# First layer of a four-layer image network: units reordered, relative rows and first maxima moved into the unit steps, keys awaited by group

## The chip, the core and the metric

The kernel runs on one core of a Trainium2 chip. A core has a matrix engine (TensorE, PE), a vector engine (VectorE, DVE), an activation engine (ScalarE, ACT), a general engine (GpSimd, POOL), a queue engine (SyncE, SP) and 16 DMA engines. The engines run their own instruction lists and meet at semaphores. The metric is the device time of one execution in microseconds (us). Three runs of the kernel before gave a median of 1070.3 us (1069.14 to 1074.38).

## What is computed

The input is one image of 32 x 32 positions with 384 channels. Four layers are added to it in turn, each behind a group normalisation:

```python
x = x + L0(gn(x))   # attention, 12 heads of 32, with pooled q, k, v and relative positions
x = x + L1(gn(x))   # router over 4 experts, top 2
x = x + L2(gn(x))   # attention with relative positions, no pooling
x = x + L3(gn(x))   # plain attention
```

The first layer, on which most of the change lies, is

```python
qkv = x @ w_qkv.T + b_qkv                     # q, k, v: 12 heads x 1024 positions x 32
q = layer_norm(dwconv3x3(q, w_pool_q), g_q, b_q)   # k and v likewise
attn = einsum('bqc,bkc->bqk', q * scale, k)
rel_h = einsum('bhwc,hkc->bhwk', r_q, Rh)     # one value for each query and key row
rel_w = einsum('bhwc,wkc->bhwk', r_q, Rw)     # one for each query and key column
attn = softmax(attn + rel_h[..., None] + rel_w[..., None, :])
o = attn @ v + q
return o @ w_proj.T + b_proj
```

## The kernel before, in words

Channels lie on the 128 partitions, so the 384 channels are three groups of four heads. All waits are written out by hand: each engine has its own list of instructions with the semaphores that it awaits, in the order of the code, and no scheduler moves them. SP and POOL also issue the copies between buffers, each from a queue that it works through in order.

**The pooled units.** q, k and v of the first layer are nine *units* (kind, group). `POOL_UNITS` orders them value, key, query. Step `u` of `pooled_qkv` holds, on PE: eight transposes if unit u-2 is a value unit; the projection of unit u+1 (`proj`, 18 matmuls into banks 0 and 1); the averages of the squares of unit u-1 (`average`); two of the nine taps of the 3x3 filter of unit u (`wproj`); and, once VectorE has done the other seven taps (`conved`), the matmul that subtracts the mean (`center`). VectorE does in step u seven taps of unit u (one at L1185, six at L1187), the low half of unit u-2 (`low`, L1156), and `post` of unit u-1 (L1169), which awaits ScalarE's reciprocal deviation (`Ln` at L927, `Exp` at L930). ScalarE also pads, shifts (L939) and writes the high half (L948). A number is kept as two half-precision parts, high and low.

**Relative rows.** Behind the nine units, `relative` computes 16 tiles of 12 matmuls from the queries and a table (`rel_tab`), eight for columns (kind 0, which reads the queries at every 32nd element) and eight for rows (kind 1, which reads runs of 32). ScalarE writes the high half of a tile (L1003), VectorE the low half (L1284). Then 16 copies (`place_rel`, L327) of 192 KB each bring them to the operands `qa` and `qb`.

**First maxima.** A block is 512 queries of one group, so there are six blocks of eight key tiles. Before the scores of a block PE computes 32 *maximum tiles* of it and VectorE reduces each to a maximum (L1203); the last of them releases `negmax` (L1295), on which the rows that are subtracted from the scores depend. In blocks 1 to 5 the maxima run beside the scores of the block ahead. Those of block 0 have no such cover.

**Attention.** For each key tile t of block b PE does the scores of four heads, ScalarE takes the exponential, PE multiplies with the values (`weigh`) and, for key tiles that POOL does not add up, adds up the row sums (`total`). POOL adds `ADDED` key tiles of a block and `ADDED_LAST` of the last block (L462). `SPREAD` gives the places of the maximum tiles between the four heads' scores, and `between` the place of `weigh`.

The first layer awaits all keys (`placed0`, `placed1` at three units each) and all one-hot rows before its first maximum tile. The one-hot rows (`onehots`, 24 copies of 128 or 130 KB) are loaded at the start, since the keys' operands `ka` and `kb` are used for nothing else.

## Time and profile before

| what | value |
|---|---|
| median of three runs | 1070.3 us |
| the profiled execution | 1074.73 us, its span 1072.9 us |
| PE busy | 937.9 us, 87% of the span |
| VectorE busy | 701.7 us, 65% |
| ScalarE, POOL busy | 464.5 us and 491.5 us |
| mean granted TensorE clock | 0.911 |
| chain that ended last | PE 63%, DVE 21%, DMA 4%, issue 4%, ACT 3% |

The shares are averages over stages with different limits: on the whole PE is the busiest engine, but in the stretch from 130 to 215 us of the span PE's digits fall and the granted clock drops, and it is in that stretch that most of the change lies. Full clock is written as 1.00 (2.4 GHz) and half as 0.50 (1.2 GHz). All times of the trace are counted from the start of the span.

### The profile page before, as it was taken

Reading aid. Unit: us, or ns where it says so; the run is one execution under the profiler, and the core shown is the slowest. Engines: PE = TensorE matmul, PEld = TensorE weight load, DVE = VectorE, ACT = ScalarE, POOL = GpSimd, SP = SyncE. Lnnn points to the kernel's source line nnn. Section 1 sums busy time; section 2 is a strip of 40 time slices with the busy share of each in tenths; the row PEclk is TensorE's granted clock in tenths of the full one; section 3 lists DMA queues with packets and bytes.
Section 4 is the critical chain, followed back from the end, with each engine's and each line's share of the span. In section 5 each row is a group of like instructions: output and inputs, shape, how many; then the busy total and the mean of one; then the engine's idle time right before and its main releaser. Section 6 shows DMA issues by size and latency. Waiting matters only on the chain.

```text
span 1072.9 us, 11953 instructions
## 1 busy us (share of the span) xinstructions
PE 937.9 (87%) x4798; PEld 366.3 (34%) x4798; DVE 701.7 (65%) x989; ACT 464.5 (43%) x493; POOL 491.5 (46%) x193
## 2 busy tenths in 40 slices
PE   3999771899999998897884899999997989999987
PEld 2444350133333324633451333333234432222212
DVE  4989862876666865314673876666826797777753
ACT  2455570055555560120450155555542205656570
POOL 0001211078888970000221088888960316877782
PEclk9999956599999999678786899999997998999999
DMA  9102239000000004000366000000002420000011
GB/s 256 29 1 49 68 84 116 1 1 1 11 12 11 11 11 150 1 0 0 89 83 124 8 1 9 4 11 11 11 14 86 113 65 1 8 8 8 11 21 60
DMA packets 33171, 41.84 MB, mean 39 GB/s; under 512 B 9600, under 2 KB 24272, under 8 KB 33116
## 3 DMA queue, kind: packets, MB, share of 16 engines
q1 hardware_dynamic: 29788, 33.21, 12.9%
q0 software_dynamic: 3328, 7.87, 4.1%
q8 instruction: 38, 0.62, 0.2%
q14 instruction: 17, 0.14, 0.0%
HBM read 14.79 MB, written 1.57 MB: 15 GB/s over the span
## 4 chain that ended last, share of the span: by engine, by line
PE 63%; DVE 21%; DMA 4%; issue 4%; ACT 3%; SPq 3%; POOL 1%; POOLq 0%; DVEq 0%; ACTq 0%
PE banks L490 63%; DVE negmax_half L1203 9%; DVE probs L1187 4%; SPq L320 3%; DMA ka<-stage 2%; DVE xn_o L1306 2%; POOL probs L462 1%; DVE xn_o L1327 1%; DMA qa<-mrow 1%; DVE values L1261 1%; DMA qa<-rinv 1%; DMA x<-in_x 1%; DVE stats L1344 1%; DVE xn_o L1117 1%; DVE x L1350 0%
## 5 line engine op out<-in xcount | busy, mean ns | idle before, releaser
L1203 DVE TENSOR_REDUCE negmax_half<-banks 128x1 f32<-128x512 f32 x576 | 377.3, 688 | 179.7 <-PE banks L490 177.4
L462 POOL TENSOR_TENSOR probs<-probs,arena 128x2048 f32<-128x2048 f32 x52 | 236.8, 4554 | 149.6 <-ACT arena L1022 143.6
L490 PE MATMUL banks<-ka,qa 96*128 96x512 f16 x576 | 231.3, 405 | 55.2 <-issue 22.0
L490 PE MATMUL banks<-qa,ka 97*128 97x512 f16 x576 | 207.5, 387 | 3.9 <-ACT probs L1022 2.7
L1022 ACT ACTIVATE arena<-banks 128x1024 f32<-128x1024 f32 x136 | 137.8, 1024 | 95.6 <-PE banks L490 93.4
L490 PE MATMUL banks<-qb,kb 128*128 128x512 f16 x384 | 147.6, 384 | 0.0
L462 POOL TENSOR_TENSOR probs<-probs,stage 128x2048 f32<-128x2048 f32 x26 | 118.9, 4572 | 17.5 <-ACT stage L1022 14.3
L490 PEld LDWEIGHTS banks<-ka,qa 96*128 96x128 f16 x576 | 56.2, 98 | 202.9 <-DVE negmax_half L1203 126.6
L490 PE MATMUL banks<-xn_o,arena 128*128 128x512 f16 x378 | 94.4, 408 | 14.7 <-DVE xn_o L1117 13.9
L490 PEld LDWEIGHTS banks<-qa,ka 97*128 97x128 f16 x576 | 55.0, 99 | 136.0 <-ACT arena L1022 34.4
L1022 ACT ACTIVATE stage<-banks 128x1024 f32<-128x1024 f32 x64 | 65.1, 1024 | 42.8 <-PE banks L490 39.7
L320 POOL DMA_DIRECT2D kb<-stage x24 | 13.0, 547 | 136.7 <-DVE stage L1156 110.4
L490 PE MATMUL banks<-arena,values 128*32 128x512 f32 x544 | 72.4, 604 | 1.1 <-ACT arena L1022 1.1
L462 POOL TENSOR_TENSOR probs<-probs,qfull 128x2048 f32<-128x2048 f32 x14 | 63.7, 4549 | 12.0 <-ACT qfull L1022 10.5
L320 POOL DMA_DIRECT2D qb<-qfull x12 | 6.4, 537 | 126.3 <-DVE qfull L1227 126.3
L490 PEld LDWEIGHTS banks<-xn_o,arena 128*128 128x128 f16 x378 | 38.8, 104 | 66.0 <-DVE xn_o L1117 15.0
L1022 ACT ACTIVATE probs<-banks 128x1024 f32<-128x1024 f32 x36 | 36.9, 1025 | 50.1 <-PE banks L490 50.1
L1327 DVE TENSOR_TENSOR xn_o<-xn_o,qa 128x512 f32<-128x512 f32 x15 | 39.5, 2661 | 26.3 <-DMA qa<-rinv 26.3
L490 PEld LDWEIGHTS banks<-qb,kb 128*128 128x128 f16 x384 | 38.1, 99 | 36.0 <-issue 1.6
L1014 ACT ACTIVATE mrow<-banks 128x512 f16<-128x512 f32 x18 | 10.7, 592 | 87.7 <-PE banks L490 87.7
L490 PE MATMUL banks<-xn_o,wproj 128*128 128x512 f32 x108 | 47.1, 595 | 1.2 <-DVE xn_o L1306 1.2
L1022 ACT ACTIVATE qfull<-banks 128x1024 f32<-128x1024 f32 x36 | 36.6, 1024 | 21.0 <-PE banks L490 20.9
(171 smaller groups left out, 1100.3 us busy)
## 6 DMA issues: line engine op xcount, KB each, us to landing
qa<-rinv SPq DMA_DIRECT2D x15, 256.0 KB
probs<-in_wqkv SPq DMA_DIRECT2D x6, 576.0 KB, 5.8
ka<-stage SPq DMA_DIRECT2D x48, 64.0 KB, 2.0
qa<-in_wqkv SPq DMA_DIRECT2D x3, 576.0 KB, 9.3
wproj<-in_wproj SPq DMA_DIRECT2D x3, 576.0 KB, 4.0
ka<-in_onehot SPq DMA_DIRECT2D x12, 130.0 KB
x<-in_x SPq DMA_DIRECT2D x3, 512.0 KB, 4.2
kb<-in_onehot SPq DMA_DIRECT2D x12, 128.0 KB
```

The source lines that it names most:

```text
L320: queue.dma_start(to, own).then_inc(L[l][("placed", "low_placed")[a] + str(n % 2)], 16)
L462: nc.gpsimd.tensor_tensor(prob(l, b, 0), prob(l, b, 0), prob(l, b, t), ALU.add)\
L490: return nc.tensor.matmul(o, lhs, rhs, start=start, stop=stop, skip_group_check=True)
L1014: nc.scalar.activation(mrow[:, :], banks[:, 5, :], ACT.Copy).then_inc(lay["rows_read"], 1)
L1022: nc.scalar.activation(prob(l, b, t)[:, 2 * p:2 * p + 2, :], banks[:, 2 * p:2 * p + 2, :], ACT.Exp).then_inc(lay["probs_ready"], 1)
L1117: nc.vector.tensor_tensor(xn16[:, 1, a, half(c)], xfull[:, a, half(c)], xn16[:, 0, a, half(c)], ALU.subtract).then_inc(xn_lo, 1)
L1187: ins = nc.vector.scalar_tensor_tensor(acc, src, w, acc, ALU.mult, ALU.add)
L1203: nc.vector.tensor_reduce(negmax_half[:, n // 2, n % 2:n % 2 + 1], banks[:, 6 + n % 2, :], AX.X, ALU.max, negate=True).then_inc(lay["max_r ...
L1261: nc.vector.scalar_tensor_tensor(values[:, :, k, :], banks[:, n % 6, 0:C].rearrange("p (g n) -> p g n", g=CH), 1 / WUP, vbias[:, :].rearra ...
L1306: nc.vector.tensor_tensor(o[:, b, :], o[:, b, :], q[:, b, :], ALU.add).then_inc(lay["o_ready"], 1)
L1327: nc.vector.tensor_tensor(o[:, b, :], o[:, b, :], inverse_rows(b), ALU.mult).then_inc(scaled, 1)
L1344: return nc.vector.bn_stats(stats[:, n % CH, n // CH, :], x[:, n % CH, half(n // CH)])
```

## The change

Five things are changed.

1. `POOL_UNITS` is query, value, key, so the queries are ready three units earlier than any key, and the value units' transposes stand in steps 5 to 7 instead of 2 to 4.
2. The 16 relative tiles are done in steps 4 to 7 of the units, four a step, in banks 0 and 1. PE has them between the taps and `center`; the third and fourth tile of a step await VectorE's low half of the first and second. VectorE has the low halves of step u-1 between the taps of step u. A projection awaits that the four tiles before it were read. The halves of queries and relative rows lie in `ka` and `kb`, so the one-hot rows can be loaded only when these were copied out: they come in three parts ahead of the keys of their group.
3. Kind 0 is written to PSUM with every fourth element of a run (16 bytes apart), so that both reads are contiguous and the halves are written in runs of four. This holds for the third layer too, which shares the code.
4. The first block's maxima use banks 0 and 1; eight are done behind the last `center`, ahead of the last unit's `post`, four more ahead of its low half, and 20 where all 32 were. They await the first group of keys only; later groups are awaited by the block that reads them.
5. In the last layer `weigh` and the totals of the block ahead are done before the first scores of a block instead of among them, the maximum tiles are spread one by one (`SPREAD`), and POOL adds three key tiles of the last block instead of four.

```diff
-ADDED_LAST = 4
+ADDED_LAST = {0: 4, 2: 4, 3: 3}
...
+        def rel_src(kind, bank):
+
+            src = banks[:, bank, 0:C]
+            if kind == 0:
+                return src.rearrange("p (g n s) -> p g n s", s=4, g=CH)
+            return src.rearrange("p (s g n) -> p s g n", s=4, g=CH)
...
-        POOL_UNITS = [(t, g) for t in (2, 1, 0) for g in range(CH)]
+        POOL_UNITS = [(t, g) for t in (0, 2, 1) for g in range(CH)]
+        REL_STEP, REL_PER_STEP = CH + 1, 4
+        FIRST_MAXIMA = 8
...
             load_rel(0, 0)
-            onehots()
-            for n, (t, g) in enumerate(POOL_UNITS[CH:]):
+            for n, (t, g) in enumerate(PLACED_UNITS):
+                if n == CH:
+                    for kind in range(2):
+                        sp.wait_ge(L[0]["rel_hi"], (kind + 1) * SIDE // 4)
+                        place_rel(sp, 0, kind, 0)
+                        if kind == 0:
+                            sp.wait_ge(L[0]["rel_placed"], 16 * GH)
+                            sp.wait_ge(L[0]["rel_low_placed"], 16 * GH)
+                    onehots(0)
...
                 place_high(0, t, g, n)
-            sp.wait_ge(L[0]["taps_read"], len(POOL_UNITS))
             load_proj(0, 0)
-            place_rel_high(0)
...
                     if u + 1 < units:
+                        if rel_tiles(u - 1):
+                            pe.wait_ge(lay["prep_read"], rel_tiles(u - 1)[-1] + 1)
                         proj(u + 1)
...
+                    if u == units:
+                        first_maxima_pass(range(FIRST_MAXIMA, MAX_TILES))
...
                     last.then_inc(lay["taps_read"], 1)
+                    for n in rel_tiles(u):
+                        if n == 0:
+                            pe.wait_ge(lay["table_lo"], 1)
+                            pe.wait_ge(lay["lo"], CH)
+                        if n % REL_PER_STEP < 2 and u + 1 < units:
+                            pe.wait_ge(lay["padded"], NHALF * (u + 2))
+                        elif n % REL_PER_STEP >= 2:
+                            pe.wait_ge(lay["prep_read"], n - 1)
+                        relative_tile(0, n, n % 2)
                     pe.wait_ge(lay["conved"], u + 1)
...
+                    if u == units - 1:
+                        pe.wait_ge(lay["rel_placed"], 16 * 2 * GH)
+                        group_ready(0, 0)
+                        first_maxima_pass(range(FIRST_MAXIMA))
...
-                          False: {0: (0, (0, 0, 0, 0), 0), 2: (0, (0, 2, 0, 0), 0), 4: (0, (0, 2, 0, 1), 1),
-                                  6: (1, (0, 2, 1, 1), 1)}}
+                          False: {0: (0, (0, 0, 0, 0), 0), 2: (0, (0, 2, 0, 0), 0), 4: (0, (1, 1, 1, 0), 1),
+                                  6: (0, (1, 1, 1, 1), 2)}}
...
-                        if t == 0 and b == BLOCKS - 1:
+                        if t == 0 and (b == BLOCKS - 1 or not rel):
                             between(b, t)
...
+                            if 1 <= tap <= len(rel_tiles(u - 1)):
+                                r = rel_tiles(u - 1)[tap - 1]
+                                relative_low(0, r, r % 2)
...
+                    if u == units + 1:
+                        for n in range(FIRST_MAXIMA, FIRST_MAXIMA + GH):
+                            maximum(0, 0, n)
                     if u >= 2:
                         low(u - 2)
+                    if u == units:
+                        for n in range(FIRST_MAXIMA):
+                            maximum(0, 0, n)
                     if 1 <= u <= units:
                         post(u - 1)
```

On PE, from the `center` of one unit to the averages of the next step. Before, with no transposes (units 4 to 7):

```order
L490 MATMUL banks<-qb,wproj 128x512 [waits l0_scaled,l0_padded]
L490 MATMUL banks<-qb,wproj 128x512 x3
L490 MATMUL banks<-probs,center 128x512 [waits l0_conved]
L490 MATMUL banks<-probs,center 128x512
L490 MATMUL banks<-xn_o,arena 128x512 [waits l0_padded]
L490 MATMUL banks<-xn_o,arena 128x512 x17
L490 MATMUL banks<-probs,average 128x512 [waits l0_logged,l0_squared]
```

Now, at the end of step 4 and the start of step 5 (`rel_tab` names the relative tiles, `ident` the transposes of a value unit):

```order
L544 MATMUL banks<-ka,rel_tab 128x96 x2
L544 MATMUL banks<-kb,rel_tab 128x96
L544 MATMUL banks<-ka,rel_tab 128x96
L544 MATMUL banks<-probs,center 128x512 [waits l0_conved]
L544 MATMUL banks<-probs,center 128x512
L597 MATMUL banks<-ident,arena 128x128 [waits l0_logged,l0_f_ready]
L597 MATMUL banks<-ident,arena 128x128 x7
L544 MATMUL banks<-xn_o,arena 128x512 [waits w_lo,l0_padded,l0_prep_read]
L544 MATMUL banks<-xn_o,arena 128x512 x17
L544 MATMUL banks<-probs,average 128x512 [waits l0_vt_read,l0_squared]
```

The tiles stand between taps and `center`, and the projection has a wait on VectorE's reads (`prep_read`) that it did not have.

On VectorE, one step. Before:

```order
L1185 TENSOR_SCALAR probs<-qa,params 128x1024 [waits l0_centered,l0_padded]
L1187 SCALAR_TENSOR_TENSOR probs<-qa,params,probs 128x1024 [waits dve_chain] x6
L1156 TENSOR_TENSOR stage<-arena,stage 128x1024 [waits l0_hi]
L1169 SCALAR_TENSOR_TENSOR arena<-banks,kgb,probs 128x1024 [waits l0_lo,l0_rstd]
L1185 TENSOR_SCALAR probs<-qb,params 128x1024 [waits l0_centered,l0_padded]
```

Now, step 5 (L1286 and L1288 are the taps, L1393 the low half of a relative tile, L1270 `post`):

```order
L1286 TENSOR_SCALAR probs<-kb,params 128x1024 [waits l0_centered,l0_padded]
L1288 SCALAR_TENSOR_TENSOR probs<-kb,params,probs 128x1024 [waits dve_chain]
L1393 TENSOR_TENSOR kb<-banks,ka 128x96x4 [waits l0_rel_hi,dve_chain]
L1288 SCALAR_TENSOR_TENSOR probs<-kb,params,probs 128x1024
L1393 TENSOR_TENSOR kb<-banks,ka 128x96x4 [waits l0_rel_hi,dve_chain]
L1288 SCALAR_TENSOR_TENSOR probs<-kb,params,probs 128x1024
L1393 TENSOR_TENSOR kb<-banks,ka 128x96x4 [waits l0_rel_hi,dve_chain]
L1288 SCALAR_TENSOR_TENSOR probs<-kb,params,probs 128x1024
L1393 TENSOR_TENSOR kb<-banks,ka 128x96x4 [waits l0_rel_hi,dve_chain]
L1288 SCALAR_TENSOR_TENSOR probs<-kb,params,probs 128x1024
L1288 SCALAR_TENSOR_TENSOR probs<-kb,params,probs 128x1024 [waits dve_chain]
L1270 SCALAR_TENSOR_TENSOR arena<-banks,params,probs 128x1024 [waits l0_vt_full,l0_rstd]
```

Four low halves of the step ahead stand behind the second to fifth tap, and `post` still ends the step.

On SP, the copies of the relative rows (L355) and what follows them now, ahead of the first group's keys (L348 copies them); before, the one-hot rows were ahead of everything and the relative rows behind the last query:

```order
L355 DMA qa<-ka 32x6x512 [waits l0_rel_hi]
L355 DMA qa<-ka 32x6x512 x3
L355 DMA qa<-ka 32x6x512 [waits l0_rel_hi,l0_rel_low_placed,l0_rel_placed]
L355 DMA qa<-ka 32x6x512 x3
L394 DMA ka<-in_onehot 65x1024
L396 DMA kb<-in_onehot 64x1024
```

Behind the second half of the relative rows come eight one-hot copies (L394 and L396 in turn), and behind these the eight copies of the keys.

## Rows read from the trace of the kernel before

**Rows 1.** Chain that ended last, first layer: start us, us, what.

```profile
51.84 0.87 PE banks L543 x8
...
118.96 0.75 DVE probs L1185
...
141.51 21.83 PE banks L490 x192
163.34 22.02 issue
...
208.28 0.20 DVE negmax L1295
```

**Rows 2.** Windows: length, busy by engine (instructions), PEclk, DMA share, GB/s.

```profile
75.00:130.00 55.00, 51.38 (x161) 22.75 (x159) 51.79 (x44) 30.75 (x33) 7.97 (x14) 1.00 0.22 53
163.40:185.40 22.00, 0.04 (x1) 0.07 (x2) 1.55 (x4) 0.47 (x1) 2.72 (x5) 0.61 1.00 122
185.40:208.50 23.10, 19.09 (x32) 3.17 (x32) 20.84 (x33) 0.00 (x0) 0.00 (x0) 0.50 0.00 0
```

**Rows 3.** Timeline, one pooled step: start us, us, engine, line, instruction.

```profile
97.31 4.05 PE L490 MATMUL banks<-xn_o,arena 128*128 128x512 f16 x18
101.19 1.88 PE L490 MATMUL banks<-probs,average 128*128 128x512 f32 x4
102.91 3.60 PE L490 MATMUL banks<-qa,wproj 128*128 128x512 f32 x8
103.11 1.11 ACT L927 ACTIVATE probs<-banks,eps_col 128x1024 f32<-128x1024 f32 x1 [1.03 <-PE banks L490]
104.26 1.06 ACT L930 ACTIVATE probs<-probs 128x1024 f32<-128x1024 f32 x1
105.33 1.22 DVE L1156 TENSOR_TENSOR stage<-arena,stage 128x1024 f16<-128x1024 f32 x1
106.34 1.88 PE L490 MATMUL banks<-probs,center 128*128 128x512 f32 x4
106.65 1.28 DVE L1169 SCALAR_TENSOR_TENSOR arena<-banks,kgb,probs 128x1024 f32<-128x1024 f32 x1
107.85 0.74 DVE L1185 TENSOR_SCALAR probs<-qb,params 128x1024 f32<-128x1024 f32 x1
107.97 1.15 ACT L939 ACTIVATE arena<-arena,kgb 128x1024 f32<-128x1024 f32 x1 [2.65 <-DVE arena L1169]
108.63 7.89 DVE L1187 SCALAR_TENSOR_TENSOR probs<-qb,params,probs 128x1024 f32<-128x1024 f32 x6
```

**Rows 4.** Windows of `rel_tab`'s instructions alone, third layer (kind 0 twice, kind 1).

```profile
528.60:529.80 1.20, 1.20 (x8) 0.85 (x9) 0.00 (x0) 0.00 (x0) 1.00 0.47 141
532.00:544.00 12.00, 12.00 (x76) 9.03 (x74) 0.00 (x0) 0.00 (x0) 0.50 0.15 40
548.50:550.10 1.60, 1.60 (x36) 1.55 (x36) 0.00 (x0) 0.00 (x0) 1.00 1.16 136
```

**Rows 5.** Groups by form, 141 to 165 us: count, busy us, mean ns, idle before.

```profile
L1284 DVE TENSOR_TENSOR probs<-banks,probs 128x384 f16<-128x384 f32 x8 | 15.3, 1911 | 4.7 <-ACT probs L1003 4.2
...
L1284 DVE TENSOR_TENSOR xn_o<-banks,xn_o 128x384 f16<-128x384 f32 x8 | 4.0, 563 | 0.0
```

**Rows 6.** Windows, while the one-hot rows are loaded.

```profile
16.00:20.00 4.00, 0.91 (x5) 0.82 (x4) 1.67 (x3) 2.16 (x3) 0.00 (x0) 1.00 1.08 193
```

**Rows 7.** Timeline, third layer: first copy of relative rows, first maximum tile.

```profile
546.55 2.65 SPq L327 DMA_DIRECT2D qa<-probs  x4
...
576.92 0.58 PE L490 MATMUL banks<-ka,qa 96*128 96x512 f16 x1 [16.36 <-DMA ka<-stage]
```

**Rows 8.** Chain that ended last, last layer, one key tile.

```profile
956.80 1.72 PE banks L490 x10
...
958.54 1.35 DVE negmax_half L1203 x2
```

**Rows 9.** Timeline, last layer: the last row sums.

```profile
1052.93 1.07 PE L490 MATMUL banks<-probs,ones 128*32 128x512 f32 x8 [2.36 <-POOL probs L462]
```

More of the change, by code:

```diff
@@ L276, in build, with values_before, rel_tiles, bank_of_maximum @@
         block = ctx.enter_context(nc.Block())
-        POOL_UNITS = [(t, g) for t in (2, 1, 0) for g in range(CH)]
+        POOL_UNITS = [(t, g) for t in (0, 2, 1) for g in range(CH)]
+        PLACED_UNITS = [unit for unit in POOL_UNITS if unit[0] != 2]
+        def values_before(u):
+            return sum(t == 2 for t, _ in POOL_UNITS[:u])
+        REL_STEP, REL_PER_STEP = CH + 1, 4
+        FIRST_MAXIMA = 8
+        def rel_tiles(step):
+            first = REL_PER_STEP * (step - REL_STEP)
+            return range(first, first + REL_PER_STEP) if 0 <= first < REL_TILES else range(0)
+        def bank_of_maximum(l, b, n):
+            return n % 2 if l == 0 and b == 0 else 6 + n % 2
         PLAIN_UNITS = {2: [(t, g) for t in (0, 1) for g in range(CH)],
@@ L300, in half_of @@
         def half_of(l, t, g, n, a):
-            return q16[l][:, a, g, :] if t == 0 and l != 3 else stage[:, n % 2, a, :]
+            return q16[l][a][:, g, :] if t == 0 and l != 3 else stage[:, n % 2, a, :]
         def placements(l, t, a):
@@ L642, in plain_qkv, with relative_tile @@
                         maxima(n, a)
+            def relative_tile(l, m, bank):
+                kind, i = m // (SIDE // 4), m % (SIDE // 4)
+                for p in range(4):
+                    pos = 4 * i + p
+                    o = banks[:, bank, p * CH * SIDE:(p + 1) * CH * SIDE].rearrange("p (g s) -> p g s", g=CH)
+                    if kind == 0:
+                        o = rel_src(kind, bank)[:, :, :, p]
+                    for a, b in PRODUCTS:
+                        q = q16[l][b].rearrange("p g (h w) -> p g h w", w=SIDE)
+                        q = q[:, :, :, pos] if kind == 0 else q[:, :, pos, :]
+                        last = mm(o, rel_tab[:, a, kind, GH * (SIDE - 1 - pos):GH * (2 * SIDE - 1 - pos)], q,
+                                  (a, b) == PRODUCTS[0], (a, b) == PRODUCTS[-1])
+                last.then_inc(L[l]["prep_full"], 1)
             def relative(l):
@@ L673, in attention @@
                 rel = l != 3
-                for i in range(2):
-                    pe.wait_ge(lay[f"placed{i}"], 16 * PLACES * CH)
+                if l:
+                    for i in range(2):
+                        pe.wait_ge(lay[f"placed{i}"], 16 * PLACES * CH)
                 if rel:
@@ L763, in attention @@
                             pe.wait_ge(lay["rows_placed"], 16 * b + 16)
+                        if t == 0 and b % NHALF == 0:
+                            low_group_ready(l, b // NHALF)
                         tiles = maxima(b, t)
@@ L856, in _ @@
             pooled_qkv()
-            relative(0)
             attention(0)
@@ L963, in pooled_qkv @@
                         deviation(u - 1)
+                        for n in rel_tiles(u):
+                            relative_high(0, n, n % 2)
                         shift(u - 1)
@@ L1018, in weights @@
                     act.wait_ge(lay["scores_ready"], 2 * KT * b + 2 * t + p + 1)
+                    if l == 0 and (b, t, p) == (0, GH - 1, 0):
+                        for i in range(2):
+                            act.wait_ge(lay[f"placed{i}"], 16 * PLACES * CH)
+                            act.wait_ge(lay[f"low_placed{i}"], 16 * LOW_PLACES * CH)
                     before = ring_at(b, t) - len(ring_slots[l])
@@ L1057, in _ @@
             pooled_qkv()
-            relative(0)
             attention(0)
@@ L1309, in attention @@
                 if l == 0:
-                    dve.wait_ge(lay["vt_read"], CH)
-                    for n in range(MAX_TILES):
-                        maximum(lay, 0, n)
+                    for n in range(FIRST_MAXIMA + GH, MAX_TILES):
+                        maximum(0, 0, n)
                 else:
@@ L1416, in _ @@
             pooled_qkv()
-            relative(0)
             attention(0)
```

216 lines of the change are left out of this document (121 added, 95 removed).

## The prediction

> **What bounds the kernel now.** I read the chain of waits of the first layer first, then the windows of the stretches that it names. The last unit's taps begin on VectorE at 118.96 us. At 141.51 the chain enters the relative tiles on PE (21.83 us), then 22.02 us that no engine explains, then the first maxima until `negmax` at 208.28 [rows 1]. The window of the unexplained stretch explains it: the DMA engines are busy all the time (share 1.00) at 122 GB/s, with every engine idle. They carry the 16 copies of relative rows. After that VectorE is busy in 20.84 of 23.10 us with 32 maxima, and PE at half clock is no limit [rows 2]. So 89.3 us lie between the last unit's taps and `negmax` (208.28 - 118.96), in three stages with three limits: PE, DMA, VectorE. The units themselves run at a step of 11.11 us (118.96 - 107.85), in which VectorE has 0.74 + 7.89 us of taps, 1.22 of low half and 1.28 of `post`, hence no gap. PE needs 3.88 for a projection, 1.72 for the averages, 3.43 for the taps (start to start) and about 1.9 for `center`, some 10.75 in all [rows 1, 3].
>
> **The change, part by part.** I take T5 to T8 as the starts of VectorE's taps of units 5 to 8.
>
> *Transposes moved.* In steps 2 to 4 PE needed 10.75 + 0.87 = 11.62 a step, 0.51 above VectorE's step; without the transposes three steps save 1.5 [rows 1, 3]. Before, T5 was 118.96 - 3 x 11.11 = 85.6; now it is 84.1.
>
> *Relative tiles.* A matmul of kind 0 takes 1.20 us / 8 = 0.15 at full clock and 12.00 / 76 = 0.158 at half; it doesn't follow the clock, so its strided read limits it. Kind 1 takes 1.60 / 36 = 0.044 [rows 4]. A tile of 12 is then 1.85 and 0.53. The writes 16 bytes apart aren't shown: below, no cost since the read is slower anyway; above, twice the time. I take no cost, the value of the nearest row. The low half took 1.91 us for kind 0 (every element 64 bytes from the next) and 0.56 for kind 1 (runs of 32) [rows 5]; runs of four lie between, and I take 0.6, since few separate places are left to write. The Trainium skill (SBUF — State Buffer, "Door 1: The DMA port swizzle") gives 16-byte lines that need at least two hits each for full bandwidth; runs of four halves are four hits. The two rows agree with that.
>
> *The steps get longer.* The cost isn't the work but its order: VectorE's second and fourth subtraction now lie in PE's way to the average that `post` awaits. Step 5, from T5, when PE has done tiles 0 and 1: two taps and a subtraction, 2.65; tile 2 to 4.5; tile 3 to 6.35; `center` to 8.25; transposes to 9.1; projection to 13.0; averages to 14.9; `Ln` and `Exp` (1.11 + 1.06 and two handshakes) to 17.2; `post` to 18.5 [rows 3, 4]. VectorE had 11.1 us of work and waits. Step 6 is 0.9 longer, since its first two tiles start only behind the taps at 14.9 + 3.43 = 18.3: 19.4. Step 7 has the short tiles, but the projection awaits the fourth subtraction at 0.75 + 4 x 1.3 + 4 x 0.6 = 8.35, which gives 12.2, 14.1, 16.4 and 17.7. So T8 = 84.1 + 18.5 + 19.4 + 17.7 = 139.7. Whether the clock holds isn't shown: it was 0.50 all through the 12 us of kind 0 [rows 4] and 1.00 through the old units [rows 2]. Below, nothing; above, `center`, transposes, projection and averages (8.4 us) at half rate in both kind-0 steps, 16.8. I take 2.5, as one spell of half rate of about 2.5 us work: T8 = 142.2.
>
> *From T8 to the first maximum tile.* The last tile's high half is done at T8 + 5.7 (4.5 + 0.53 + 0.6). Then eight copies of relative rows (1.57 MB, high and low), eight of one-hot rows (1.06 MB) and eight of keys (0.52 MB) must land. At 122 GB/s for the first [rows 2] and 193 GB/s for the others [rows 6] that is 12.9 + 5.5 + 2.7 = 21.1, so T8 + 27. If bandwidth were free, SP's issue alone (20 copies at about 0.6, its row has four in 2.65 [rows 7]) would give about T8 + 20. I take 27. What is queued behind: VectorE is through with unit 7 at about T8 + 13.5 and its low half at 18.6, then stands before the first maximum; `post` of unit 8 stands behind eight maxima.
>
> *Maxima.* 32 took 208.28 - 185.36 = 22.9, or 0.70 each [rows 1]. Eight end at 27 + 6.3. The averages of unit 8 come on PE behind the eighth tile, 3.4 at half clock (PE will have been idle as it was when the clock fell to 0.61 [rows 2]), then 2.2 of `Ln` and `Exp` and 1.3 of `post`: 27 + 12.5. 24 maxima (16.8), the low half 1.2 and the reduction 0.2 end at T8 + 57.7, so `negmax` at 199.9 instead of 208.28: **8.4 us earlier**. Keys of later groups and the one-hot rows for them are issued beside these maxima, under cover of 30 us.
>
> *Third layer.* PE's kind-0 tiles last 8 x 1.85 = 14.8 whatever the halves cost. The halves at 0.6 instead of 1.91 end two reads earlier, so the first copy goes out some 2.4 before 546.55. DMA was the limit from there to the first maximum tile at 576.92, which PE awaited for 16.36 [rows 7]: 2.4 earlier. Bounds: 0 and 3.
>
> *Last layer.* A key tile is 1.72 on PE and 1.35 for two maxima in a row, 3.14 with handshakes [rows 8]. One by one the ring is a maximum tile, `weigh`, a tile with its latency and two maxima: 0.22 + 0.97 + 0.38 + 1.39 + 0.05 = 3.0. Six key tiles in five blocks save 0.14 each, 4.2, of which I keep 2.5, as `weigh` ahead of the scores waits for an exponential that it didn't wait for. With three additions POOL ends 4.7 earlier, but PE only waited 2.36 for it [rows 9] and gets 0.87 of totals more: 1.5. Together 4.0; bounds 0 and 7.
>
> Sum: 8.4 + 2.4 + 4.0 = 14.8. From the profiled 1074.73 that gives 1059.9. The median of the runs shown is 1070.3; a gain in waits carries over, so **1055.5 us**, with 1046 to 1066 for this case.
>
> **The rivals.**
> *Slower: the strided PSUM writes.* Place: the 96 kind-0 matmuls of the first layer and as many in the third. At 0.30 us instead of 0.15 a tile is 3.7. Step 5 gets 6.9 longer (two tiles late, two in the chain), step 6 as well; the third layer's tiles 14.8. The sum is -14.8 + 13.8 + 14.8 + 2.4 = +16: 1086. It decides from about 0.22 us a matmul on. For it: such a write stands nowhere in the trace. Against it: the read is already 0.15 against 0.044 [rows 4], and read and write overlap. The Trainium skill (PSUM — Partial Sum Buffer, "Specifications (TRN2)") says that any access pattern that isn't contiguous slows matmuls significantly; if it adds up, this is the result, if it hides under the read, nothing changes. No run here shows it yet.
> *Nothing: the clock falls.* Half rate in both kind-0 steps costs 16.8 instead of 2.5, and the sum ends at 0: 1070. In all three long steps it costs 25, and the time is 1078. For it: 0.50 in the kind-0 window [rows 4]; against it: there PE did nothing else, here 11.6 us of other work stand in each step.
> *The halves stay slow.* At 1.91 the fourth subtraction ends at 13.8 and a kind-0 step lasts 23.1: 9 more in the first layer, no gain in the third: 1067.
> *Faster than forecast.* The clock holds and SP's issue is the limit: 2.5 + 7 more: 1046.
>
> **How the numbers follow.** The sum 0.50, faster than it 0.10, slow halves 0.08, clock in two steps 0.14, clock in all 0.08, PSUM 0.10. A difference under 0.5% (5.4 us) can't be told from none. The first two are faster but for an edge, with some of the third: 0.62. The fourth and the edges give the same: 0.18. Slower: 0.20. The range that leaves out 2 in 10 is 1044 to 1079: it cuts off the PSUM case and the tails.
>
> **What would show it.** Right: steps of unit 5, 6 and 7 of 17 to 20 us on VectorE with a wait before `post`; the first maximum tile 25 to 29 us behind the last unit's taps with the DMA share near 1; no relative tiles between the units and the maxima; low halves of 0.6 us. Wrong: tiles of kind 0 over 2.2 us (PSUM), a granted clock of 0.5 in the units, the first layer's `negmax` later than 208, or a last layer with key tiles still at 3.14.

## The result and the profile after

The changed kernel takes 1064.18 us (median of 6 runs, 1062.40 to 1065.27) against 1073.95 us before (6 runs beside them); the ratio is 0.992, with a 95% interval of 0.9903 to 0.9936. That is 6.9 to 10.4 us faster. The forecast was 14.8 us faster. Its direction held and the time lies in its range, but its size did not: at most 10.4 of the 14.8 us are there. The profiled execution took 1065.27 us, its span is 1063.5.

The page's busy times (PE with weight loads and the others) and its chain of waits (shares of the span) show where the time still is:

```profile
PE 942.2 (89%) x4806; PEld 359.8 (34%) x4806; DVE 676.3 (64%) x989; ACT 441.7 (42%) x493; POOL 486.4 (46%) x192
...
PE 74%; DVE 16%; DMA 4%; ACT 3%; SPq 2%; issue 2%; DVEq 0%; ACTq 0%
```

PE has 74% of the chain, 63% before: VectorE fell from 21% to 16% and the time that no engine explains from 4% to 2%.

VectorE's timeline of the first layer (start, length, engine, line, instruction; in brackets the idle time before it and what ended it) gives the steps of the forecast. L1286 is the start of a unit's taps, L1270 `post`, L1393 a relative low half, L1314 a first maximum, L1408 `negmax`:

```profile
82.39 0.76 DVE L1286 TENSOR_SCALAR probs<-kb,params 128x1024 f32<-128x1024 f32 x1
84.50 0.56 DVE L1393 TENSOR_TENSOR kb<-banks,ka 128x384 f16<-128x384 f32 x1
...
99.98 1.28 DVE L1270 SCALAR_TENSOR_TENSOR arena<-banks,params,probs 128x1024 f32<-128x1024 f32 x1 [6.89 <-ACT probs L1025]
101.19 0.74 DVE L1286 TENSOR_SCALAR probs<-ka,params 128x1024 f32<-128x1024 f32 x1
...
120.79 0.75 DVE L1286 TENSOR_SCALAR probs<-kb,params 128x1024 f32<-128x1024 f32 x1
...
139.38 0.74 DVE L1286 TENSOR_SCALAR probs<-ka,params 128x1024 f32<-128x1024 f32 x1
...
169.08 5.47 DVE L1314 TENSOR_REDUCE negmax_half<-banks 128x1 f32<-128x512 f32 x8 [11.16 <-PE banks L544]
...
198.11 0.19 DVE L1408 TENSOR_REDUCE negmax<-negmax_half 128x16 f16<-128x32 f32 x1
```

The steps of units 5, 6 and 7 are 18.80, 19.60 and 18.59 us long (forecast 18.5, 19.4, 17.7), `post` waits 6.89 us in them, the low half takes 0.56, and the last unit's taps start at 139.38 (139.7 without the allowance for the clock, 142.2 with it). That this is so near is partly luck: the three steps took 57.0 us where 55.6 were forecast without the allowance (58.1 with it), but unit 5's taps started at 82.39 instead of 84.1. Between the first unit's taps and those of unit 5 there were 55.26 us before (30.38 to 85.64) and are 53.13 now (29.26 to 82.39), so the moved transposes gave 2.1 us where 1.5 were forecast, and another 1.1 came ahead of the first taps. The first maximum starts 29.7 us later, and `negmax` comes at 198.11 instead of 208.28 [rows 1]: 10.2 us earlier where 8.4 were forecast.

Windows of the same stretch (length, busy time of each engine and its instructions, granted clock, DMA share, GB/s):

```profile
100.00:112.00 12.00, 12.00 (x66) 7.54 (x65) 10.79 (x12) 4.24 (x7) 1.51 (x3) 1.00 0.10 23
120.80:139.40 18.60, 15.77 (x95) 8.60 (x93) 11.52 (x14) 8.49 (x11) 0.00 (x0) 0.91 0.01 2
146.00:160.00 14.00, 7.48 (x17) 2.95 (x16) 7.47 (x7) 7.38 (x8) 4.25 (x8) 0.99 1.06 149
160.00:168.40 8.40, 0.00 (x0) 0.00 (x0) 0.00 (x0) 0.00 (x0) 1.96 (x4) 0.50 1.00 202
```

In a kind-0 step PE is busy all the time, at full clock. In the step with the short tiles the granted clock is 0.91, so a part of it ran at half rate. Two kernels of the next section do this step in the same order at 1.00, and it takes 17.31 us there (the third kernel) and 17.32 (the kernel with the old layout): the spell costs 1.3 us, and at full clock the step is 0.4 under its forecast. From 146 to 168.4 the DMA engines are the limit, as before [rows 2], with 149 and 202 GB/s where there were 122. They carry 3.8 MB in this time (149 x 14.0 + 202 x 8.4) where the forecast had counted 3.15; among the rest are POOL's copies of the keys' low halves. So the forecast of the length came near by two misses that partly cancel, too few bytes and too low a rate.

The third layer's first maximum tile stands at 563.57 instead of 576.92 [rows 7]; 2.9 of these 13.35 us were won in that layer (forecast 2.4). At its end the kernel is 13.7 us ahead of before. In the last layer it loses some of that again. Distances of two `negmax`, that is one block, and the time from the last of them to the end:

| | before | after | forecast for the change |
|---|---|---|---|
| five blocks of the last layer | 142.56 | 147.08 | -2.5 |
| one block, from the third on | 28.75 | 29.83 | |
| last `negmax` to the end | 51.1 | 49.2 | -1.5 |

So the blocks give back 4.5 us where 2.5 were to be won. Another 1.6 us are lost ahead of the last layer's first `negmax`, in code that the change leaves alone. 13.7 - 1.6 - 4.5 + 1.9 makes the 9.5 us of the two profiled executions.

What a block looks like now, at its head, on PE (`qfull,values` is `weigh` of the block before, `ones` its totals, `qa,ka` a score, `ka,qa` a maximum tile):

```profile
929.54 0.39 PE L544 MATMUL banks<-ka,qa 96*128 96x512 f16 x1
930.66 1.07 PE L544 MATMUL banks<-qfull,values 128*32 128x512 f32 x8 [0.73 <-ACT qfull L1124]
931.55 1.04 PE L544 MATMUL banks<-stage,ones 128*32 128x512 f32 x8
...
933.38 0.39 PE L544 MATMUL banks<-qa,ka 97*128 97x512 f16 x1
```

And VectorE in the same place:

```profile
928.19 2.48 DVE L1314 TENSOR_REDUCE negmax_half<-banks 128x1 f32<-128x512 f32 x4 [0.47 <-PE banks L544]
934.02 3.71 DVE L1314 TENSOR_REDUCE negmax_half<-banks 128x1 f32<-128x512 f32 x6 [3.35 <-PE banks L544]
```

PE waits 0.73 us for the exponential, then does the weighing and two totals; only at 933.38 comes the first score. VectorE stands for 3.35 us. The work that could fill the wait, scores and maximum tiles, now stands behind it.

### The profile page after: what moved, and what is told of

Its sections match the earlier page's. It is cut to its first block, busy times and chain, and to the rows that moved or that the text cites. A ratio compares the mean times of both kernels' runs of the same rounds, so it can differ in the third digit from the quotient of the medians.

```text
span 1063.5 us, 12003 instructions
## 1 busy us (share of the span) xinstructions
PE 942.2 (89%) x4806; PEld 359.8 (34%) x4806; DVE 676.3 (64%) x989; ACT 441.7 (42%) x493; POOL 486.4 (46%) x192
## 4 chain that ended last, share of the span: by engine, by line
PE 74%; DVE 16%; DMA 4%; ACT 3%; SPq 2%; issue 2%; DVEq 0%; ACTq 0%
PE banks L544 73%; DVE negmax_half L1314 6%; DVE xn_o L1419 2%; DMA kb<-in_onehot 1%; DVE xn_o L1439 1%; DVE probs L1288 1%; DMA ka<-stage 1%; SPq L348 1%; ACT probs L1124 1%; DVE values L1373 1%; DMA qa<-rinv 1%; DVE stats L1456 1%; DVE xn_o L1218 1%; DVE x L1462 0%; DVE stage L1339 0%
## 5 line engine op out<-in xcount | busy, mean ns | idle before, releaser
L1314 DVE TENSOR_REDUCE negmax_half<-banks 128x1 f32<-128x512 f32 x576 | 374.3, 686 | 178.0 <-PE banks L544 175.7
L544 PE MATMUL banks<-qa,ka 97*128 97x512 f16 x576 | 213.0, 388 | 2.8 <-ACT probs L1124 2.7
L544 PE MATMUL banks<-xn_o,arena 128*128 128x512 f16 x378 | 93.2, 404 | 14.7 <-DVE xn_o L1218 13.9
L504 POOL TENSOR_TENSOR probs<-probs,qfull 128x2048 f32<-128x2048 f32 x13 | 58.9, 4530 | 13.0 <-ACT qfull L1124 11.6
L348 POOL DMA_DIRECT2D qb<-qfull x12 | 6.4, 536 | 125.1 <-DVE qfull L1339 125.1
L348 POOL DMA_DIRECT2D qb<-kb x12 | 7.2, 604 | 73.7 <-DVE kb L1257 73.7
L1288 DVE SCALAR_TENSOR_TENSOR probs<-ka,params,probs 128x1024 f32<-128x1024 f32 x30 | 38.5, 1282 | 0.8
```

Source lines behind the costliest of these rows:

```text
L348: queue.dma_start(to, own).then_inc(L[l][("placed", "low_placed")[a] + str(n % 2)], 16)
L504: nc.gpsimd.tensor_tensor(prob(l, b, 0), prob(l, b, 0), prob(l, b, t), ALU.add)\
L544: return nc.tensor.matmul(o, lhs, rhs, start=start, stop=stop, skip_group_check=True)
L1288: ins = nc.vector.scalar_tensor_tensor(acc, src, w, acc, ALU.mult, ALU.add)
L1314: nc.vector.tensor_reduce(negmax_half[:, n // 2, n % 2:n % 2 + 1], banks[:, bank_of_maximum(l, b, n), :], AX.X, ALU.max, negate=True).then ...
```

## The experiments

The kernels are counted in the order in which they stand here, as the expectations do. A block is the distance of two `negmax` in the last layer, from the third block on. All times are medians, to be held against 1064.2 for the changed kernel; the intervals are of the ratio to the kernel before, whose own median beside each group of runs lay between 1071.9 and 1074.0.

**The last layer undone, whole and in halves.** The first edit brings back both parts, the second only the numbers, the third only the place of `between`:

```diff
-                          False: {0: (0, (0, 0, 0, 0), 0), 2: (0, (0, 2, 0, 0), 0), 4: (0, (1, 1, 1, 0), 1),
-                                  6: (0, (1, 1, 1, 1), 2)}}
+                          False: {0: (0, (0, 0, 0, 0), 0), 2: (0, (0, 2, 0, 0), 0), 4: (0, (0, 2, 0, 1), 1),
+                                  6: (1, (0, 2, 1, 1), 1)}}
...
-                        if t == 0 and (b == BLOCKS - 1 or not rel):
+                        if t == 0 and b == BLOCKS - 1:
                             between(b, t)
...
```

> The changed kernel with both edits of the last layer's order undone (the first maxima spread as before, the weighing and the totals of the block before back between the second and third scores); three additions in the last block stay. Theory: the ring of a key tile in the changed order holds the exponential of the second pair, and the weighing at the head of a block waits for one too, so the edit costs what the two traces show, 29.83 instead of 28.73 us a block in five blocks. Undone, a block is 28.7 again, the key tile 3.14, and the kernel 4 to 5 us faster than the changed kernel, some 1060. Rival, the prediction's ring: the edit gains 2.5 us and the longer blocks of the profiled run come from elsewhere; undone, the kernel is 2.5 slower, some 1066.5.

> The changed kernel with only the spread of the maxima in the last layer as before; the weighing stays at the head of a block. Theory: the key tiles alone have hardly changed (3.16 against 3.14), so six of them in five blocks give back 0.6 us; the block stays above 29.5 us and the kernel is within 1.5 us of the changed one, some 1063.5. Rival: the spread is what costs, above all in the tile with six maxima; then this kernel takes most of the 4.5 us, some 1060, and the block falls under 29.

> The changed kernel with only the weighing and the totals back between the second and third scores of a block's first key tile; the maxima stay spread. Theory: the stretch from negmax to the second key tile is 9.9 us instead of 10.9, the block 28.8 to 29.0, the kernel 3.5 to 4.5 us faster than the changed one, some 1060. Rival: the order at the head costs nothing, the kernel stays within 1 us of the changed one and the block at 29.8.

| kernel | median us | ratio to before, 95% interval | a block |
|---|---|---|---|
| changed | 1064.18 | 0.9903 to 0.9936 | 29.83 |
| both undone | 1060.58 | 0.9866 to 0.9908 | 28.7 |
| spread undone | 1063.53 | 0.9886 to 0.9928 | 29.61 |
| place undone | 1060.97 | 0.9858 to 0.9903 | 28.7 |

Undoing both makes the kernel 3.6 us faster by the medians; the two intervals still overlap a little, but the blocks in the traces leave no doubt, and of their 1.1 us the place of the weighing alone gives all. The spread of the maxima is worth 0.2 us a block at one place and nothing at the other. The same head of a block with the weighing back among the scores, on PE:

```profile
953.38 0.39 PE L544 MATMUL banks<-ka,qa 96*128 96x512 f16 x1
953.94 0.39 PE L544 MATMUL banks<-qa,ka 97*128 97x512 f16 x1 [0.18 <-DMA qa<-mrow]
...
954.61 0.38 PE L544 MATMUL banks<-ka,qa 96*128 96x512 f16 x1
954.92 1.06 PE L544 MATMUL banks<-arena,values 128*32 128x512 f32 x8
```

Two scores and two maximum tiles stand where PE had waited for the exponential, and the weighing behind them no longer waits.

**What sets a key tile.** The prediction let a key tile fall from 3.14 to 3.0 us. It is 3.16 in the changed kernel, on PE:

```profile
947.42 1.07 PE L544 MATMUL banks<-arena,values 128*32 128x512 f32 x8
948.42 0.39 PE L544 MATMUL banks<-ka,qa 96*128 96x512 f16 x1
948.64 0.38 PE L544 MATMUL banks<-qa,ka 97*128 97x512 f16 x1
948.86 0.38 PE L544 MATMUL banks<-ka,qa 96*128 96x512 f16 x1
949.08 0.59 PE L544 MATMUL banks<-qa,ka 97*128 97x512 f16 x2
...
950.58 1.06 PE L544 MATMUL banks<-stage,values 128*32 128x512 f32 x8
```

and ScalarE beside it:

```profile
949.50 1.02 ACT L1124 ACTIVATE stage<-banks 128x1024 f32<-128x1024 f32 x1 [1.21 <-PE banks L544]
```

The fourth score ends at 949.46, its pair's exponential runs from 949.50 to 950.52, and the next weighing starts at 950.58. That looks like a ring (a closed loop of waits, whose length is the least time of a key tile) through the exponential that the prediction had left out. The fourth kernel is the first one with this ring shortened by one maximum tile:

```diff
-                          False: {0: (0, (0, 0, 0, 0), 0), 2: (0, (0, 2, 0, 0), 0), 4: (0, (0, 2, 0, 1), 1),
+                          False: {0: (0, (0, 0, 0, 0), 0), 2: (0, (0, 2, 0, 0), 0), 4: (0, (1, 1, 0, 1), 1),
```

> As the first of these kernels, but a key tile with four maxima has the third and fourth scores beside each other, behind one maximum: weighing, maximum, scores 3, scores 4, maximum, scores 1, maximum, scores 2, maximum. It tests the ring. Theory: the exponential of the second pair starts one maximum tile (0.22 us) earlier than in the changed order, which takes the exponential's ring from 3.16 to 2.94; the ring of the maxima over two banks then sets about 3.05. Key tile 3.05, block 28.2, kernel 7 us faster than the changed one, 1057. Rival: the order of the scores is no matter and VectorE's maxima set 3.14 in any order; block 28.7 as in the first kernel, 1060.

It took 1060.44 us (0.9857 to 0.9902) with blocks of 28.7: the rival's numbers, and my 3.05 fell. Its key tile, on PE:

```profile
943.07 1.07 PE L544 MATMUL banks<-arena,values 128*32 128x512 f32 x8
944.07 0.39 PE L544 MATMUL banks<-ka,qa 96*128 96x512 f16 x1
...
945.90 0.39 PE L544 MATMUL banks<-ka,qa 96*128 96x512 f16 x1
946.22 1.07 PE L544 MATMUL banks<-arena,values 128*32 128x512 f32 x8
```

on VectorE:

```profile
944.50 2.54 DVE L1312 TENSOR_REDUCE negmax_half<-banks 128x1 f32<-128x512 f32 x4 [0.61 <-PE banks L544]
```

and on ScalarE:

```profile
944.93 1.02 ACT L1122 ACTIVATE arena<-banks 128x1024 f32<-128x1024 f32 x1 [1.17 <-PE banks L544]
```

The exponential ends at 945.95 there, 0.27 us before the weighing: it is out of the ring. What holds now are the two banks of the maxima. The first tile is issued behind the weighing (1.00), VectorE starts on it 0.43 later, two maxima take 1.27, the fourth tile follows 0.13 behind the second maximum, and the weighing 0.32 behind that: 3.15. By this sum no order of the scores would change that, as long as four maxima over two banks lie between two weighings; only these orders were run. Two attempts to break this ring followed. The first parts the weighing: one maximum tile (`inner`) goes between its second and third head, and the first half awaits only the first pair's exponential.

```diff
...
+                        if j == 2 and inner is not None:
+                            inner()
+                            pe.wait_ge(lay["probs_ready"], 2 * KT * b + 2 * t + 2)
...
```

> As the first kernel (the last layer's order as before), but in the last layer the weighing of a key tile is parted in two, with one maximum between its second and third matmul, and the first part awaits only the first pair's exponential. It tests what sets the key tile at 3.15 in each of the orders so far. Theory: a ring over the two banks of the maxima: weighing 1.00, the tile's 0.43 until VectorE starts, two maxima 1.27, 0.13 until the tile that reuses the bank, 0.32 of it until the next weighing, in all 3.15, whatever the order of the scores, since four maxima over two banks lie between two weighings. A maximum inside the weighing breaks it: the key tile falls to PE's own 2.75 to 2.85, the block to 26.7, the kernel 10 us under the first one, 1050. Rival: the exponential of the second pair or VectorE's sum of work holds the key tile at 3.1; then 1060.

It took 1090.1 us (1.0141 to 1.0187), neither theory's number. PE's rows show why:

```profile
955.31 1.05 PE L544 MATMUL banks<-arena,values 128*32 128x512 f32 x4
956.30 0.39 PE L544 MATMUL banks<-ka,qa 96*128 96x512 f16 x1
956.62 1.05 PE L544 MATMUL banks<-arena,values 128*32 128x512 f32 x4
```

Half a weighing takes 1.05 us, as long as the whole (1.06 at 943.07 above). Its four heads write to four sets of 32 partitions, and their matmuls run beside each other; parted, they cost PE another microsecond in every key tile. A block is 34.65 us, and PE was busy for 79.61 of 80 us from 900 to 980, so this kernel says nothing of the ring. The Trainium skill (TensorE: Matmul & The Clock Gate, "Part 3: Packing small matmuls — row/col tiling") says that matmuls in different 32-wide tiles of the array run concurrently; the two equal times agree.

The second attempt shortens the maxima, which then read only half of their columns, in the orders of the third and of the fourth kernel:

```diff
-                                        banks[:, bank_of_maximum(l, b, n), :],
+                                        banks[:, bank_of_maximum(l, b, n), 0:HALF // (2 if l == 3 else 1)],
```

> The third kernel (the weighing where it was before, the maxima spread as in the change) with the last layer's maxima reading only the first half of each tile's columns, so that VectorE's part of a key tile falls from four of 0.63 us to four of about 0.36. That part of the computation is left out in this kernel. It tells two rings apart. Both rings binding: the ring of the maxima falls under PE's own 2.75, but the ring through the exponential stays (weighing 1.00, maximum 0.22, third scores 0.22, maximum 0.22, fourth scores 0.38, exponential 1.06, 0.07): key tile still 3.13 to 3.17, block 28.4 to 28.7, kernel as the third one, some 1061. Maxima alone binding: key tile 2.75 to 2.85, block under 27, kernel 1051.

> The fourth kernel (third and fourth scores beside each other) with the same half maxima, that part of the computation left out. Both rings binding: without the ring of the maxima the exponential's shorter ring decides, key tile 2.9 to 2.95, block about 27.4, kernel 6 us under the fourth one, 1054. Maxima alone binding: 2.75 to 2.85 here as in the kernel beside it. Neither: still 3.15.

The weighings of two key tiles on PE, in the changed order:

```profile
954.00 1.07 PE L544 MATMUL banks<-probs,values 128*32 128x512 f32 x8 [0.24 <-ACT probs L1122]
...
957.15 1.07 PE L544 MATMUL banks<-arena,values 128*32 128x512 f32 x8 [0.24 <-ACT arena L1122]
```

and with third and fourth score together:

```profile
951.23 1.07 PE L544 MATMUL banks<-probs,values 128*32 128x512 f32 x8
...
954.17 1.06 PE L544 MATMUL banks<-arena,values 128*32 128x512 f32 x8
```

With the shorter maxima the changed order stays at 3.15 us and PE waits 0.24 for the exponential in six of a block's eight key tiles; with the pair together it is 2.94, the number expected of two rings. A block is 28.3 and 27.4. The times, 1051.48 and 1047.43 us, are 10 and 7 under what I expected (the first even is the number of the other theory, whose key tile it doesn't have), since the maxima are shorter in the layer's other stretches too (its first block alone is 3.7 us shorter than in the third kernel); for the question only the key tile counts. The other order of the scores alone (the fourth kernel) leaves it at 3.15, shorter maxima alone leave it at 3.15, and only both together shorten it. So there are two rings of nearly the same length, 3.15 through the maxima and 3.16 through the exponential. The prediction had the first, at 3.0, and not the second.

**The first layer: layout, order, queue.** The next kernel writes the kind-0 tiles to PSUM as before:

```diff
-            if kind == 0:
-                return src.rearrange("p (g n s) -> p g n s", s=4, g=CH)
...
-                    if kind == 0:
-                        o = rel_src(kind, bank)[:, :, :, p]
...
-                    return v[:, :, :, 4 * i:4 * i + 4]
+                    return v[:, :, :, 4 * i:4 * i + 4].rearrange("p g h w -> p w g h")
```

> The changed kernel with the kind-0 relative tiles laid out as before: PE writes each matmul's result contiguously, and ScalarE and VectorE place it again as separate halves 64 bytes apart. It gives the price of the strided writes on PE and that of the slow halves together. Theory: PE's matmul falls only from 0.163 to the 0.150 to 0.158 us of the kernel before, and the low halves are back at 1.9 us; the two banks then make the kind-0 steps 23 us long instead of 18.8 and 19.6, and the third layer loses its 2.9. Kernel 10 to 12 us slower than the changed one, 1075. Rival: the strided write costs PE clearly (a matmul falls under 0.14 when it goes), and with that the kind-0 steps hardly get longer; kernel within 4 us of the changed one, 1066.

1076.79 us (1.0025 to 1.0058): 12.6 slower than the changed kernel, slower than before too. Low halves take 1.85 to 2.06 us again, and the units' taps start at

```profile
83.40 0.76 DVE L1282 TENSOR_SCALAR probs<-kb,params 128x1024 f32<-128x1024 f32 x1
...
107.13 0.74 DVE L1282 TENSOR_SCALAR probs<-ka,params 128x1024 f32<-128x1024 f32 x1
...
131.60 0.74 DVE L1282 TENSOR_SCALAR probs<-kb,params 128x1024 f32<-128x1024 f32 x1
...
148.92 0.74 DVE L1282 TENSOR_SCALAR probs<-ka,params 128x1024 f32<-128x1024 f32 x1
```

so the kind-0 steps are 23.7 and 24.5 us long. Not all of that is the halves. PE stands for some 3.1 us in each of them (in the first, 2.21 and 0.82 for VectorE's low halves), and the granted clock is 0.78 and 0.79 where it was 1.00; PE is busy for 1.8 and 1.7 us longer. In the third layer the stretch from the queries' last low half to the first maximum is 50.3 us again, 47.4 in the changed kernel. The third step, at full clock here, is 17.3. PE's matmuls did not get shorter: 0.164 us from start to start without the strided writes (18 from 83.19 to 86.14) and 0.164 with them in the changed kernel (33 from 81.68 to 87.09), both at a granted clock of 1.00. The strided write is free under this strided read; I had still expected a hundredth. The Trainium skill (PSUM — Partial Sum Buffer, "Specifications (TRN2)") says that any access pattern that isn't contiguous slows matmuls significantly; here, beside this read, the write's pattern does not.

The following kernel tests whether the long steps are a matter of order, as the prediction said. The averages of unit u-1 come ahead of the projection of unit u+1 in steps 5 to 8, and ScalarE's `Ln` and `Exp` ahead of the padding:

```diff
...
-                        proj(u + 1)
...
                         last.then_inc(lay["var_full"], 1)
+                    if average_first:
+                        project_next()
...
```

> The changed kernel with the averages of unit u-1 ahead of the projection of unit u+1 on PE in the steps that follow relative tiles, and ScalarE's Ln and Exp ahead of the padding likewise. The prediction says that a step is long by its order (the projection and VectorE's subtractions in the way to the averages), not by its work. If that is so, all three steps fall to 14 to 16 us, the first maxima start 8 us earlier and the kernel is near 1055. Rival, read from the trace of after: PE is busy in the whole of a kind-0 step (11.6 us of old work and four tiles of 1.97), so the two kind-0 steps stay within 1 us, only the step with the short tiles falls from 18.6 to about 15, and the kernel is 3 to 4 us faster than the changed one, 1060.5.

1065.42 us (0.9909 to 0.9951), no gain. VectorE's taps and one wait:

```profile
83.58 0.76 DVE L1296 TENSOR_SCALAR probs<-kb,params 128x1024 f32<-128x1024 f32 x1
...
101.11 0.76 DVE L1296 TENSOR_SCALAR probs<-ka,params 128x1024 f32<-128x1024 f32 x1 [1.09 <-ACT ka L1020]
...
106.37 0.56 DVE L1403 TENSOR_TENSOR kb<-banks,ka 128x384 f16<-128x384 f32 x1 [3.19 <-ACT ka L1107]
...
122.16 0.75 DVE L1296 TENSOR_SCALAR probs<-kb,params 128x1024 f32<-128x1024 f32 x1 [1.09 <-ACT kb L1020]
...
139.57 0.75 DVE L1296 TENSOR_SCALAR probs<-ka,params 128x1024 f32<-128x1024 f32 x1 [1.09 <-ACT ka L1020]
```

The wait before `post` shrinks, but the relative tiles come later and VectorE waits for them instead (3.19). The two kind-0 steps are 17.5 and 21.1 us, 38.6 together against 38.4. Order only moves the wait; PE's work, 11.6 us and four tiles of 1.97, sets these two steps. The third step is 17.4, not the 15 that I had read from PE's work there: so the rival was right on two steps and wrong on the third. Nor is the 1.2 us under the changed kernel's 18.6 a gain of the order: the granted clock of this step is 1.00 here, and in the changed order the step takes 17.3 at that clock.

The last of these holds POOL's low rows of kind 1 back:

```diff
+                        if kind == 1:
+                            pool.wait_ge(L[0]["placed1"], 16 * PLACES * 2)
                         place_rel(pool, 0, kind, 1)
```

> The changed kernel with POOL's four copies of low relative rows of kind 1 held back until the first group of keys has landed; the first maxima don't read them. Theory: the stretch from the last unit's taps to the first maximum tile is bound by what the DMA engines carry, so 0.79 MB less at 133 to 158 GB/s lets the first maximum tile start 5 us earlier (T8 + 24 instead of 29), negmax comes 4 to 5 us earlier and the kernel is at 1060. Rival: the issue on SP's queue and the wait for the copies before it are the limit; the tile moves by less than 1 us and the kernel stays at 1064.

1057.11 us (0.9816 to 0.9868), 7.1 faster than the changed kernel. VectorE's first maximum and `negmax`, where the last unit's taps start at 140.45:

```profile
163.00 5.26 DVE L1316 TENSOR_REDUCE negmax_half<-banks 128x1 f32<-128x512 f32 x8
...
192.00 0.19 DVE L1410 TENSOR_REDUCE negmax<-negmax_half 128x16 f16<-128x32 f32 x1
```

The first maximum starts 22.6 us behind the taps instead of 29.7. I had counted 0.79 MB for 5 us; the low half of the first keys, 0.26 MB, stands behind them on POOL's queue and left the stretch too. 1.05 MB at 149 GB/s is 7.0. So the stretch was bound by bytes, whichever engine issues them. The Trainium skill (DMA: Bandwidth & Descriptors, "Issuing engines are not separate DMA queues") says that transfers started by different engines run on the same 16 DMA engines and interleave; the trace agrees, as holding back POOL's copies let SP's land 7.1 us sooner. In this kernel the DMA share falls to 0.64 from 158 to 162.5, ahead of its first maximum tile, so bytes alone are no longer the limit there.

**What beats both.** Late low rows and the weighing back in its place, and the same with the last averages ahead of the first maxima on PE:

```diff
...
                     if u == units - 1:
+                        pe.wait_ge(lay["squared"], units)
+                        pe.wait_ge(lay["logged"], units - 1)
+                        for c in range(NHALF):
+                            last = mm(banks[:, 2 + c, :], average[:, :], square[:, half(c)], True, True)
+                        last.then_inc(lay["var_full"], 1)
                         pe.wait_ge(lay["rel_placed"], 16 * 2 * GH)
...
```

> The changed kernel with the two things that gained, together: POOL's low rows of kind 1 held back until the first keys have landed, and the last layer's weighing back between the scores. If the two are independent their gains add up: 7.1 and 3.2 under the changed kernel's 1064.2, so 1054. If the earlier start of the later layers shifts clock or transfers, one of the two gains is lost and the time is 1057 to 1061.

> The same with one more edit: the averages of the last pooled unit stand ahead of the first eight maxima on PE, not behind them. In the kernel with the late low rows VectorE waited 4.96 us for the post of that unit behind eight maxima. Theory: that wait goes, negmax comes 4 to 5 us earlier and the kernel is at 1049 to 1050. Rival: PE reaches the averages so late, or at half clock, that the first maxima are pushed back by as much; then 1053 to 1055.

The first takes 1052.59 us (0.9774 to 0.9826 of before): 11.6 under the changed kernel, 10.3 were expected, the gains add up. The second takes 1051.15 (0.9784 to 0.983), which can't be told from the first. Its `negmax` is 5.5 us nearer to the last unit's taps (46.0 against 51.5), as meant, but PE's and VectorE's next rows show where that goes:

```profile
194.49 0.58 PE L546 MATMUL banks<-qa,ka 97*128 97x512 f16 x1 [3.32 <-DMA qa<-mrow]
```

```profile
186.25 0.19 DVE L1413 TENSOR_REDUCE negmax<-negmax_half 128x16 f16<-128x32 f32 x1
...
195.96 0.69 DVE L1319 TENSOR_REDUCE negmax_half<-banks 128x1 f32<-128x512 f32 x1 [4.07 <-PE banks L546]
```

PE now waits 3.32 us for the maxima's row (`mrow`), whose copy SP issues at

```profile
190.81 0.60 SPq L414 DMA_DIRECT2D qa<-mrow  x1
```

behind the last one-hot rows, keys and a load of weights in its queue. A copy that had been hidden is the next limit.

## Why the prediction was right and wrong

- **Steps of the units.** Right in their lengths (18.8, 19.6 and, at full clock, 17.3 against 18.5, 19.4, 17.7), wrong in the reason. "The cost isn't the work but its order" fails: with another order the two kind-0 steps last as long together, and the third is 17.4 against 17.3 at the same clock. In the kind-0 steps the chain that the prediction walked through was almost nothing but PE's own work. In the third step PE is busy for 14.3 and VectorE for 11.5 of 17.3 us, so waits are left in it; which order would remove them is not shown.
- **Clock.** An allowance of 2.5 us; 1.3 was lost, in one spell in the third step. The rival in which half rate fills both kind-0 steps did not come: 1.00 there. With the old layout, where PE waits for the halves, it came in part: 0.78 and 0.79.
- **Slow halves and strided writes.** The term of 0.6 us for the low half measured 0.56. Taken back, the layout costs 12.6 us, near the 9 and 2.4 of the rival's sum, though in the two steps PE is busy for 3.5 us longer at the lower clock, which that rival did not have. The rival of the strided writes is refuted by equal matmuls.
- **To the first maximum.** T8 + 27 was forecast, T8 + 29.1 is PE's first tile; bound by bytes, as said, which the late low rows confirm, though both the bytes and the rate were taken too low. `negmax` came 10.2 us earlier, not 8.4: T8 came 2.8 us before 142.2, of which 1.7 was already there at unit 5 and 1.1 is allowance that was not used, and `negmax` came 1.0 later behind T8 than the 57.7 of the sum.
- **Third layer.** 2.9 against 2.4.
- **Last layer.** Here the prediction failed, by 7.0 us in the trace (-2.5 forecast, +4.5 measured) and 6.1 by the medians (3.6 with both edits undone). The term for the spread maxima, "one by one the ring is ... 3.0", came out at 3.16. Its five parts, 0.22, 0.97, 0.38, 1.39 and 0.05, measure 0.32, 1.00, 0.43, 1.27 and 0.13 in the fourth kernel, 3.15 in all; and the exponential makes a second ring of 3.16 that the sum did not have. The prediction named what the weighing ahead of the scores waits for, and took 1.7 us off for it; it did not ask what stands behind the waiting instruction: four scores, on which ScalarE and VectorE wait too. That is 1.1 us a block. The sign that the prediction had named for this step being wrong, key tiles still at 3.14, is what came. Of the step only the tail held, 1.9 against 1.5.
- **Still open.** The 1.6 us before the last layer's first `negmax`. In the trace the lead over before is 14.7 us at 830 and 12.0 at that `negmax`. In between ScalarE waits 4.57 us for a copy (`qa<-stage`) where it waited 2.84 for VectorE before, and the granted clock is 0.92 from 830.3 to 836.5 and 0.96 from there to `negmax` where it was 1.00. Why the copy lands later isn't shown. The first block after it also varied, between 26.4 and 27.8 us over kernels with the same code there, so it may be scatter; that was not tried apart.

With the last layer undone the kernel is 11.8 us under the kernel before beside it (1060.58 against 1072.39), near the 12.3 us that the other terms make (8.4, 2.4 and 1.5). That is partly luck: in the traces these three are 10.2, 2.9 and 1.9, and 1.6 were lost again elsewhere.

## What to carry to other kernels

A ring is summed over all that it passes, with each handshake from a row, and then the second longest ring is summed too: where two stand within 0.02 us, breaking one gives nothing. Before an instruction is moved ahead of others on an in-order engine, write down what will stand behind its wait, and which engines live on that. When a stretch is bound by bytes, ask first which of its transfers nobody needs yet, on every queue, and what stands behind those.

## What was not expected of the hardware

Two heads of a weighing take PE as long as four (1.05 and 1.06 us), as the four lie on different partitions and run together; parting such a group doubles its price. A 128x96 matmul that reads every 32nd element takes 0.164 us whether it writes its result 16 bytes apart or contiguously.
